# Squares of the rotated keys kept on 128 rows, the lower 64 of them zeros

## The diff under test

`kpe_sq` gets 128 partitions instead of 64. VectorE writes zeros once into the lower 64, in its queue behind the last copy of queries (it waits for a matmul of head 7's queries, whose weights lay in that memory). The second matmul of `key_norms` then has 128 rows of weights and of data, and TensorE waits once more, for the zeros. ScalarE's squares still fill the first 64 rows.

```diff
-    m.kpe_sq = at("kpe_sq", [64, S], BF16, 120)
+    m.kpe_sq = at("kpe_sq", [128, S], BF16, 120)
...
         t.matmul(out, m.pick[:, 15 - h:143 - h], m.ksq[:, sl], start=True, stop=False)
-        t.matmul(out, m.pick[0:64, 15 - h:143 - h], m.kpe_sq[:, sl], start=False, stop=True).then_inc(*pe.up("k norms", h, n))
+        t.wait_ge(*s.dve.at("k pe zeros"))
+        t.matmul(out, m.pick[:, 15 - h:143 - h], m.kpe_sq[:, sl], start=False, stop=True).then_inc(*pe.up("k norms", h, n))
...
+    v.wait_ge(*s.pe.at("q", 15))
+    v.memset(m.kpe_sq[64:128, :], 0.0).then_inc(*dve.up("k pe zeros"))
     for h in range(LOOK):
         for n in (0, 2):
             key_rows(h, n, m.ps_k[0][:, :])
...
-            a.activation(m.kpe_sq[:, :], m.kpe[0:64, :], AF.Square).then_inc(*act.up("k pe squares"))
+            a.activation(m.kpe_sq[0:64, :], m.kpe[0:64, :], AF.Square).then_inc(*act.up("k pe squares"))
```

## The program it belongs to

```python
x = L0_attn_x                                    # (4, 2048, 2048)
h = _layernorm(x)
q = rmsnorm(h @ w_dq, g_q) @ w_uq                # 16 heads of 128 + 64 rotated
kv = rmsnorm(h @ w_dkv, g_kv)                    # 512 wide
k_nope = kv @ w_uk                               # 16 heads of 128
v = kv @ w_uv                                    # 16 heads of 128
k_pe = apply_rope(h @ w_kr, cos, sin)            # 64 wide, the same for all heads
scores = (q_nope . k_nope + apply_rope(q_pe) . k_pe) * 192 ** -0.5
out = softmax(causal(scores)) @ v
x = x + out @ w_o
h = _layernorm(x)
x = x + ((silu(h @ Wg.T) * (h @ Wu.T)) @ Wd.T)   # W = (int32 - 128) * scale
```

## Where the time went without the edit

| what | before |
|---|---|
| time, median of 3 (lowest to highest) | 1795.45 us (1795.34 to 1797.06) |
| span of the profiled execution, slowest core (core 4) | 1793.9 us |
| spans of the 8 cores | 1786.2 to 1793.9 us |
| PE busy over the span | 1660.3 us (93%) |
| DVE, ACT, POOL busy | 682.5, 449.0, 230.3 us |
| chain that ended last, PE's share | 85% |
| 340 to 374 us: PE busy, granted clock | 30.86 us, 0.95 |
| 374 to 680 us (loop with keys and norms): PE, DVE, ACT busy; clock | 279.28, 154.38, 173.30 us; 1.00 |
| 680 to 1100 us: PE busy, clock | 405.01 us, 0.98 |
| first head's four maxima (L885, 0.68 us each) start at | 358.26, 358.91, 359.55, 360.19 us |

### Profiler output for the unedited kernel

The page is one execution under the profiler, slowest core; times in us unless marked ns, Lnnn a source line. Parts: engine busy times, 40 slices in busy tenths (PEclk is TensorE's granted clock), DMA queues, the critical chain, the costliest instruction groups (busy, mean ns, idle before and its releaser), DMA issues.

```text
span 1793.9 us, 24220 instructions; the slowest of 8 cores (1786.2 to 1793.9 us)
## 1 busy us (share of the span) xinstructions
PE 1660.3 (93%) x8487; PEld 785.5 (44%) x8648; DVE 682.5 (38%) x936; ACT 449.0 (25%) x753; POOL 230.3 (13%) x448
## 2 busy tenths in 40 slices
PE   1679999989999999799999999999999999999996
PEld 1445544434444444344444444444444444444443
DVE  5555437354555554354322222222222221414322
ACT  2544426645555556222200000000000000000000
POOL 1000003144444443100000000000000000202101
PEclk9889999999999999899999999999999999999998
DMA  8742042101121112445544434443444345757542
GB/s 209 165 118 71 1 72 35 24 13 17 21 37 25 25 25 48 106 188 194 205 149 171 149 141 148 171 151 141 144 172 153 141 144 185 217 182 248 176 140 71
DMA packets 34980, 214.92 MB, mean 120 GB/s; under 512 B 5296, under 2 KB 5296, under 8 KB 13232
## 3 DMA queue, kind: packets, MB, share of 16 engines
q1 hardware_dynamic: 23840, 164.33, 25.7%
q0 software_dynamic: 11024, 49.03, 12.5%
HBM read 219.34 MB, written 16.78 MB: 132 GB/s over the span
## 4 chain that ended last, share of the span: by engine, by line
PE 85%; DVE 4%; issue 4%; ACT 3%; DMA 1%; POOL 1%; DVEq 0%; ACTq 0%; POOLq 0%; SPq 0%
PE ps_up__57 L1199 8%; PE ps_gate__56 L1199 8%; PE ps_gate__58 L1199 8%; PE ps_up__59 L1199 8%; PE ps_cx__45 L696 3%; PE ps_f__48 L624 3%; PE ps_sm__47 L697 2%; PE ps_v__28 L523 2%; PE ps_cq__30 L487 2%; PE ps_kv__27 L473 1%; PE ps_y__61 L1253 1%; PE ps_y__63 L1253 1%; PE ps_y__65 L1253 1%; PE ps_y__67 L1253 1%; PE ps_y__66 L1253 1%
## 5 line engine op out<-in xcount | busy, mean ns | idle before, releaser
L1272 DVE TENSOR_SCALAR ring<-stg 128x2048 bf16<-128x2048 int32 x132 | 156.6, 1219 | 166.2 <-PE ps_y__67 L1253 131.8
L1199 PE MATMUL ps_gate__56<-h2T,ring 128*128 128x512 bf16 x688 | 154.5, 379 | 2.4 <-ACT h2T L1332 1.3
L1199 PE MATMUL ps_up__57<-h2T,ring 128*128 128x512 bf16 x691 | 154.9, 379 | 0.7
L1199 PE MATMUL ps_up__59<-h2T,ring 128*128 128x512 bf16 x690 | 154.6, 379 | 0.7
L1199 PE MATMUL ps_gate__58<-h2T,ring 128*128 128x512 bf16 x690 | 154.6, 379 | 0.7
L1148 POOL DMA_DIRECT2D y<-y x28 | 16.6, 593 | 868.5 <-DVE y L1319 868.2
L1302 DVE SCALAR_TENSOR_TENSOR act<-ps_up__59,sup_c__7,gate 128x1024 bf16<-128x1024 f32 x22 | 28.2, 1284 | 225.8 <-PE ps_up__59 L1199 225.8
L1302 DVE SCALAR_TENSOR_TENSOR act<-ps_up__57,sup_c__7,gate 128x1024 bf16<-128x1024 f32 x22 | 28.2, 1284 | 221.4 <-PE ps_up__57 L1199 221.4
L429 POOL TENSOR_TENSOR p<-p,mask__3 128x64 bf16<-128x64 bf16 x256 | 83.9, 333 | 200.0 <-ACT p L1094 193.9
L1199 PEld LDWEIGHTS ps_gate__56<-h2T,ring 128*128 128x128 bf16 x704 | 68.8, 98 | 84.3 <-issue 1.7
L1199 PEld LDWEIGHTS ps_up__59<-h2T,ring 128*128 128x128 bf16 x704 | 69.0, 98 | 83.0
(11 more groups left out here) (299 smaller groups left out, 2650.1 us busy)
## 6 DMA issues: line engine op xcount, KB each, us to landing
stg<-wg SPq DMA_DIRECT2D x44, 1024.0 KB, 7.1
stg<-wu SPq DMA_DIRECT2D x44, 1024.0 KB, 4.9
stg<-wd SPq DMA_DIRECT2D x44, 1024.0 KB, 5.5
x<-x_oth SPq DMA_DIRECT2D x8, 1024.0 KB, 14.3
x<-x_own SPq DMA_DIRECT2D x8, 1024.0 KB, 5.8
wo_sb<-w_o POOLq DMA_DIRECT2D x16, 512.0 KB, 5.3
x1t<-x_own SPq DMA_DIRECT2D x8, 1024.0 KB, 5.8
x_scr<-x1t POOLq DMA_DIRECT2D x8, 1024.0 KB, 4.3
```

Source lines behind the costliest of these rows:

```text
L1199: i = t.matmul(pp[:, nt * 512:(nt + 1) * 512], m.ring[g % RING][:, c * 128:(c + 1) * 128], m.h2T[:, c:c + 1, nt * 512:(nt + 1) * 512], sta ...
L1272: v.tensor_scalar(m.ring[i % RING][:, :], m.stg[i % STG][:, :], -128.0, None, ALU.add).then_inc(*dve.up("cast", i))
```

## A guess before measuring

The prediction took TensorE to bound the loop. Gaps of 10.4 us less 2.6 us waited away left 7.8 us, plus 0.5 us before the loop, zeros costing nothing or 0.1 us: 1787.2 us, 8 in 10 between 1784.0 and 1790.5.

## Measured

Faster: a run takes 0.64% less time than it did.

The changed kernel takes 1784.75 us (median of 4 runs, 1784.49 to 1784.96), against 1795.49 us beside it. The ratio is 0.9936, with a 95% interval from 0.9922 to 0.995: faster by some 11 us (by the interval, 9 to 14).

What follows compares the result with a forecast made beforehand.

Steps and rivals of the forecast that it cites:

- it is the switch that costs: Around the 64-row matmul of a norm: two gaps of 0.10 us come from switching row forms, 0.20 us per call.
- The loop is bound by TensorE, so gaps removed from it count: Attention loop: TensorE is busy 279.28 of 306 us; 52 calls times 0.20 us are 10.4 us.
- The first norm of each head saves nothing, since the second waits for VectorE's maximum behind the normalising: In 13 heads of the loop, the first call's saving is waited away at the second norm: 13 x 0.20 = 2.6 us.
- The loop gives 7.8 us: Attention loop: 10.4 us of removed gaps, less 2.6 us waited away at second norms, leave 7.8 us.
- The 12 norms before the loop give 0.5 us, the zeros cost nothing or 0.1 us: Before the loop: VectorE's maxima soon set the pace, leaving 0.5 us; the 1.77 us memset fits a 1.90 us idle stretch.
- the prediction's case for a slower kernel: Gaps only hide other waits, and the memset delays first keys by 1.8 us: 1797.3 us; slower by over 0.2%: 0.03.

## Afterwards

### Why the prediction was right in its mechanism and short by a quarter

The main cause. In `key_norms`, called four times per head (a "norm" below), TensorE lost 0.10 us each time it went from a matmul on 128 (or 65) rows to one on 64 rows, and again on the way back: in the kernel before the steps around the 64-row matmul were 0.31 and 0.32 us, after the change 0.22 and 0.21. Of the 10.7 us by which the median fell, 9.6 are in the attention loop: from VectorE's first to its last normalising of a pass the cores took 352.04 us on average, and 342.47 us after the change. With the zeros, the larger tile and the additional wait kept and the matmul back on 64 rows, the gain vanished (ratio 0.9998). With 65 rows the loop took 342.7 us, so filling all 128 is not needed. With the 64-row matmul cut in two, one behind the other, the loop stayed at 352.2 us: two matmuls of one form have no gap between them, it is the switch that costs, as the prediction had put it. The trace shows what is missing at a switch: in step, the weights of a matmul are loaded 0.22 us ahead, while the matmul before it runs; those of the 64-row matmul, and of the one behind it, were loaded only 0.004 us before their matmul began. A load takes 0.09 to 0.10 us, as long as the gap. Whether the gap is that load, no longer hidden, or whether both wait for the matmul before to come to its end, no run separates.

The Trainium skill, "TensorEngine Tiling (Array Packing)", Key Properties, says that a change of the tiling mode, and not just of the tile, drains TensorE. The traces do not name a mode; if 64 rows are another mode than 65 or 128, they agree: 0.10 us at each switch to and from the 64-row form, none within a form.

Point by point:

- *The loop is bound by TensorE, so gaps removed from it count.* Right. Removed gaps reached the end wherever no wait stood behind them: from the second norm of a head to the third, from the third to the fourth, and from the fourth to the normalising behind it took 0.21 us less each.
- *The first norm of each head saves nothing, since the second waits for VectorE's maximum behind the normalising.* Right. With the first norms alone on 128 rows a head took 23.76 us, the kernel before 23.77. The wait at the second norm grew from 8.6 to 11.3 us, by 2.7 us, close to 13 heads times 0.21 us.
- *The loop gives 7.8 us.* This is the term of the sum that failed, by its size: the loop gave 9.6. Three norms in 13 heads at 0.21 us (two gaps measured together, where 0.20 was taken) are 8.2 us. The rest, some 0.12 us a head, stands behind the last norm of each head: with the last norms alone on 128 rows a head gained 0.33 us, 0.12 us beyond its two gaps. What changed there besides the gaps is an order, for which the prediction had no term. A head's bound (VectorE's upper bound of the scores, worked out behind the fourth norm, 0.74 us) and a causal mask on GpSimd start 0.05 us apart; before, the bound came first and the mask took 0.85 us instead of 0.30, with TensorE waiting 0.54 us for it. Without the gaps TensorE's chain to the mask gains 0.20 us, but the chain over the maximum to the bound gains only 0.10 us, because one of the two gaps lay behind the norm; so the mask now starts first. The collision moved to the next mask, which took 0.57 us, and TensorE's wait for it was 0.27 us: the order gave back only part of the loss. Before the change, a wait that only put the mask ahead of the bound made the kernel faster by 0.23% and a head by 0.35 us; there the first two masks took 0.30 us each and only the third was lengthened, to 0.44 us. That this order decides time is thus shown, and that the extra 0.12 us comes with the last norm as well; that it is worth just 0.12 us after the change was not isolated. In the trace it shows from the normalising that ends the head's last pass to the next head's first norm: 10.24 us on average before, 10.12 after the change, 9.88 with the wait.
- *The 12 norms before the loop give 0.5 us, the zeros cost nothing or 0.1 us.* The first was near, the second wrong. Between the first matmul of keys and the first of scores seven of eight cores took 22.75 us before, all took 23.1 with the zeros in place but the matmul on 64 rows, and the two cores that kept the full clock there took 22.7 after the change. So the norms gave 0.4 us and the zeros cost 0.4 (not 1.8, as the prediction's case for a slower kernel had it): together nothing. The memset took 1.76 us as estimated from that of another tile with the same columns, but it began 0.48 us after VectorE had come free. With 0.04 us behind it that is 2.28 us in a gap of 1.90, and the copy of the first keys started 0.38 us later against the keys' first matmul (1.51 in place of 1.13 us). The estimate left out the time before the memset's start.
- *What is left.* The loop explains 9.6 of the 10.7 us, the entry nothing. The remaining 1.1 us are not settled; they lie within the interval of the measurement (9 to 14 us). Outside the loop the stages of single cores differ by 2 to 4 us within one execution, with stretches at the lower clock among the causes, and the kernel with 65 rows, whose loop was the same, came out at a ratio of 0.9954 instead of 0.9936. That the time came within 2.5 us of the 1787.2 us forecast owes a little to luck: the loop's term was 1.8 us too small, and the 0.4 us of the zeros, not foreseen, took some of that back.

On the mask and the bound, the Trainium skill, "SBUF — State Buffer", Who interferes with whom, says that VectorE in some modes and GpSimd share a pair of ports as an exclusive lock, and that the order of issue decides who blocks. By that rule the trace agrees for GpSimd: as the second it took 0.85 us, until 0.16 us behind the end of the bound at 397.24. For VectorE it takes a further step. Behind a mask that went on for 0.26 us into the bound, the bound took 0.80 us instead of 0.74; with the wait added to the kernel before, a mask that started 0.03 us behind the bound still took 0.30 us, went on for 0.33 us into the bound, and the bound took 0.88 us. The order of the recorded starts therefore does not decide alone. Both bounds grew by the mask's overlap less 0.20 us, as if a bound needed the shared ports only 0.20 us after its recorded start; a mask that has waited ends 0.17 us behind the bound though it takes 0.30, as if it needed them 0.14 us after its own start. So read, a mask 0.03 us behind the bound still comes first, and one 0.05 us or more behind it waits. This is worked out from these rows and was not tested.

### What to carry to other kernels

Read TensorE's losses from the steps between starts, not from its busy share: that was 93% before and after, since a matmul that lasts 0.38 us hides a step of 0.31 instead of 0.22. And before busy times are compared, compare the numbers of matmuls recorded. One matmul on 64 rows among larger ones costs two gaps of 0.10 us here, and a 65th row of zeros takes both away. And when a chain on the critical engine gets shorter, look which pairs of operations on other engines stand a few hundredths of a microsecond apart: the new order may add to the gain or take from it.

### What was not expected of the hardware

A wait more can make a kernel faster: VectorE held back until a mask on GpSimd had run gave 0.35 us a head. A mask that started 0.05 us behind the bound had taken 0.85 us and ended 0.17 us after it; one that started 0.03 us behind the bound took 0.30 us.

TensorE's granted clock halves for a few microseconds where the loop begins, not on every core. From the windows of core 0 before, and then of core 2 after (start and end us, length; busy us of PE, PEld, DVE, ACT, POOL; granted clock; DMA share; GB/s):

```profile
368.00:372.00 4.00, 2.19 (x8) 0.59 (x7) 3.76 (x6) 1.80 (x3) 0.62 (x1) 0.89 0.00 1
372.00:376.00 4.00, 3.92 (x11) 1.50 (x12) 1.39 (x5) 1.44 (x4) 1.38 (x4) 0.50 0.02 5
```

```profile
368.00:372.00 4.00, 2.00 (x8) 0.77 (x8) 3.62 (x8) 1.48 (x2) 1.15 (x2) 1.00 0.02 5
372.00:376.00 4.00, 3.38 (x20) 1.88 (x21) 1.85 (x6) 2.78 (x7) 1.66 (x5) 1.00 0.00 1
```

With 2.19 us of matmuls in 4 us the clock of the first core fell to half (1.2 of 2.4 GHz) and stayed there for the next 4 us; the other had as little work (2.00 us) and kept 1.00. From the first scores to the first normalising the two took 13.5 and 10.9 us. The change alone does not decide it: with the zeros but the matmul on 64 rows, whose loop was as long as before, that stretch took 10.9 us on one core and 13.7 us on another of the same execution.
